# A two-layer transformer block: the next unit's h and layer norm moved into the running unit, and h computed with tokens on partitions

## The chip, the cores and the metric

The kernel runs on one core of a Trainium2 chip. Its time is the device time of one execution in microseconds; several executions are timed and the median is given. Five engines work beside each other, each in the order of its own program: TensorE (PE, matmuls into eight PSUM banks), VectorE (DVE), ScalarE (ACT), GpSimd (POOL) and SyncE (SP, which here only issues DMAs). They wait for one another through semaphores.

## The reference

`x` is 4 batches of 1024 tokens with 128 features. Four blocks follow, each added to `x` after a layer norm. Only the second, third and fourth are touched here:

```python
# block 2: a recurrence over the 4 batches (the time axis), 1024 tokens side by side
def step(c, xt):
    ft = sigmoid(xt @ wf.T + c @ uf.T + bf)
    it = sigmoid(xt @ wi.T + c @ ui.T + bi)
    gt = tanh(xt @ wc.T + c @ uc.T + bc)
    return ft * c + it * gt
c_final = scan(step, c0, x)
h = tanh(einsum('tbi,oi->tbo', x, wo) + c_final @ uo.T + bo)   # added to x
# block 3: chunked linear attention, 8 heads, features exp(y), exp(-y); then rmsnorm, @ Wo.T
# block 4: top-2 of 8 experts, each 128 -> 512 -> gelu -> 128
```

Block 1 is ordinary softmax attention with 16 heads. What matters of block 2 is its last line: the part with `c_final` is the same for all four batches of a token position, and only the part with `x` differs.

## The kernel before

The first some 640 us are block 1 and the recurrence, batch by batch. The rest is written out by hand in one list, `ORDER`, made by `unit_order`. Every engine walks through the same list and does its own part of each job, so the list sets the order on all engines at once. Its entries are (job, unit, half).

A **unit** is two batches times one half of their tokens (512 tokens each): `UNITS = ((0, 0), (2, 0), (0, 1), (2, 1))`, first batch and half of the tokens. A unit's two halves in the list (`.0` and `.1`) are its two batches. The jobs of a unit, in order:

- `hx`, `h`: PE makes h before the tanh in one bank for each batch, the part with x (`wh`) and then the part with the state (`uh`, `C2`); ACT applies tanh with the bias. Before the change, features stand on partitions, and `hT` turns the result back with PE before DVE adds it to x.
- `ln2`, `ln2a`: DVE computes the statistics and scales of the layer norm and normalises batch `.0` (`normalise`), ACT normalises batch `.1`.
- `x2T`, `qf`, `kf`, `v`, `kt`: PE turns the normed rows, projects q, k and v, and turns k; ACT evacuates each bank.
- `S`, `A..`, `O.`, `on.`: the states of the chunks, the masked products inside chunks, the outputs and their turn back. DVE masks `S` (L1247) and `A` (L1255), ACT copies `O` and `on`.
- `rms`, `rms2`, `onT`, `wo1`: the head norm on DVE, its turn and the output product, added to x by DVE. These, and everything after them, belong to unit n but are run while unit n+1 runs.
- `ln3`, `ln3n`, `x3T`, `gate`, `top2`, `top2n`, `pos`, `rows`: the layer norm for the experts, the gate, the choice of two experts, the place of each row in the experts' lists (a small product on PE whose result DVE turns into indices), and 16 indirect DMAs from POOL, which put the unit's rows into DRAM by expert.
- `list`, `tile`, `home`, `out`: DVE makes the list of expert tiles; SP loads each tile's weights and rows; PE turns the rows (`xT`), does the up product (L1750) and, one tile later, the down product (`dn`, L1735); DVE notes where rows come from (`home`) and scales results (`out`); POOL scatters them. Tiles 0 to 24 have 256 rows, 25 to 45 have 128.

PSUM banks are given out in the order of the list: banks 0, 1, 4 and 5 in turn for most jobs, the pairs (2, 3) and (6, 7) for `A..`. A job waits until the one that had its bank before has been read. So a bank whose reader stands late in its engine's queue holds up whatever comes four turns later on PE.

Of the kernel before, what the change touches and what calls it, by code (L numbers as in the profile page):

```python
# [148 lines left out]
def unit_order():  # L149
# [22 lines left out]
    put(0, "fig_f", "oT3", "fig_i", "fig_g", "hx.0", "hx.1")  # L172
    put(1, "attT")
    put(0, "recur", "h.0", "h.1", "hT.0", "hT.1")
    for n in range(len(UNITS)):
# [31 lines left out]
        if o >= 0:  # L207
            rows(o, 0, 1, 2, 3)
        if last:
            order.append(("list", 1, None))  # L210
# [8 lines left out]
    order.append(("out", 1, None))  # L219
# [32 lines left out]
ALONE = ("list", "rows", "home", "out", "ln2", "ln2a", "hx", "oT3", "ln3", "ln3n", "rms", "rms2", "top2", "top2n", "recur", "x1n")  # L252
# [61 lines left out]
def build(nc, x, w_qkvg, b_qkvg, qn_w, kn_w, w_o0, b_o0, w_gates, u_gates, b_gates, w_h, u_h, b_h, c_in,  # L314
          w_q1, w_k1, w_v1, w_o1, fm_q, fm_k, fb_q, fb_k, rms_w, w_g, w_1, b_1, w_2, b_2, consts, out):
    with ExitStack() as ctx:
# [127 lines left out]
        lead_squares = sem("lead_squares"); first_stored = sem("first_stored")  # L444


        with ExitStack() as part:
# [198 lines left out]
            def _(sp):  # L646
# [205 lines left out]
            def _(v):  # L852
# [468 lines left out]
            def _(act):  # L1321
# [89 lines left out]
                for job, u, a in ORDER:  # L1411
# [11 lines left out]
                    elif job == "h":  # L1423
                        copy(tag, hT[:, a], ACT.Tanh, bias=bh[:])
# [29 lines left out]
                    elif job == "onT":  # L1454
                        copy(tag, onT[:, a])
                    elif job == "ln3n":
                        act.wait_ge(scale3_ready, u + 1)
                        if u:
                            act.wait_ge(rows_placed, 16 * 2 * UT * u)
                        x = tiles_of(u)  # L1460
                        for t in range(HT):
# [8 lines left out]
            @block.tensor  # L1470
            def _(pe):
# [284 lines left out]
                for job, u, a in ORDER:  # L1756
# [9 lines left out]
                    elif job == "hx":  # L1766
                        h = 2 * (b0 + a) + hf
                        k = bank(f"h.{u}.{a}")
                        pe.matmul(ps[:, k], wh[:], xn1T[:, h * HN:(h + 1) * HN], start=True, stop=False)
# [10 lines left out]
                    elif job == "h":  # L1780
                        k, _ = at(tag)
                        pe.wait_ge(c_ready, 2 * B + hf)
                        pe.matmul(ps[:, k], uh[:], C2[:, hf * HN:(hf + 1) * HN], start=False, stop=True).then_inc(full[k], 1)
                    elif job == "hT":
                        was_read(f"h.{u}.{a}")
                        transposed(tag, lambda t: hT[:, a, t * P:(t + 1) * P])
# [167 lines left out]
```

## Time and profile before

| | |
|---|---|
| median of 3 runs | 1058.72 us (1058.41 to 1058.95) |
| the profiled execution's own time | 1059.59 us |
| its span in the profile | 1057.5 us |
| PE busy | 926.6 us, 88% of the span |
| ACT busy | 682.7 us, 65% |
| DVE busy | 486.2 us, 46% |
| POOL busy | 161.0 us, 15% |
| mean granted TensorE clock | 0.943 of full |

The profile is one execution. Busy times overlap; what ends the kernel is the chain of waits, of which 64% of the span is PE and 11% is DVE. In this profile the transposes that begin a unit (`x2T.0`) start at 662.30, 712.22, 766.08 and 820.97 us for units 0 to 3; the tiles' stretch begins with tile 1 at 876.20, and the last matmul is at 1032.6.

In the trace's rows a matmul of float32 operands is counted as two instructions, a transpose as one.

### The profile page before, as it was taken

Reading aid. Unit: us, or ns where it says so; the run is one execution under the profiler, and the core shown is the slowest. Engines: PE = TensorE matmul, PEld = TensorE weight load, DVE = VectorE, ACT = ScalarE, POOL = GpSimd, SP = SyncE. Lnnn points to the kernel's source line nnn. Section 1 sums busy time; section 2 is a strip of 40 time slices with the busy share of each in tenths; the row PEclk is TensorE's granted clock in tenths of the full one; section 3 lists DMA queues with packets and bytes.
Section 4 is the critical chain, followed back from the end, with each engine's and each line's share of the span. In section 5 each row is a group of like instructions: output and inputs, shape, how many; then the busy total and the mean of one; then the engine's idle time right before and its main releaser. Section 6 shows DMA issues by size and latency. Waiting matters only on the chain.

```text
span 1057.5 us, 19671 instructions
## 1 busy us (share of the span) xinstructions
PE 926.6 (88%) x6551; PEld 484.5 (46%) x6551; DVE 486.2 (46%) x1653; ACT 682.7 (65%) x959; POOL 161.0 (15%) x183
## 2 busy tenths in 40 slices
PE   3289999999999999999999997989798979899980
PEld 1123232333333333333332333667666668799880
DVE  6805325263453453463311325464848475633334
ACT  1078999888888888888888982433343435445560
POOL 3000000000000000000000020000060507577641
PEclk9589999999999999999999999899989889899995
DMA  5330321402302303313803300000010144468886
GB/s 161 76 104 2 118 95 71 142 2 90 122 0 92 119 0 108 103 46 102 254 26 102 109 1 1 1 1 2 1 43 2 42 153 137 152 205 274 271 267 241
DMA packets 65018, 101.44 MB, mean 96 GB/s; under 512 B 8093, under 2 KB 43812, under 8 KB 64936
## 3 DMA queue, kind: packets, MB, share of 16 engines
q1 hardware_dynamic: 59376, 90.50, 26.9%
q0 software_dynamic: 4320, 8.53, 2.3%
q10 hardware_dynamic: 1248, 1.45, 0.6%
q8 instruction: 43, 0.70, 0.3%
q14 instruction: 31, 0.25, 0.1%
HBM read 57.72 MB, written 47.86 MB: 100 GB/s over the span
## 4 chain that ended last, share of the span: by engine, by line
PE 64%; DVE 11%; ACT 9%; issue 8%; SPq 3%; DMA 3%; ACTq 1%; DVEq 0%; POOL 0%; POOLq 0%
PE ps L1619 17%; PE ps L1605 14%; ACT prob L1378 6%; PE ps L1750 4%; PE ps L1735 4%; PE ps L1795 3%; PE ps L1572 2%; PE ps L1569 2%; PE ps L1719 2%; PE ps L1714 2%; PE ps L1518 2%; PE ps L1830 2%; PE ps L1496 2%; DVE prob L1255 1%; DVE st L1131 1%
## 5 line engine op out<-in xcount | busy, mean ns | idle before, releaser
L1378 ACT ACTIVATE prob<-ps 128x1024 f32<-128x1024 f32 x512 | 495.7, 1022 | 109.8 <-PE ps L1605 102.6
L1619 PE MATMUL ps<-prob,V_st 128*32 128x512 f32 x2048 | 275.0, 609 | 0.0
L1605 PE MATMUL ps<-QK_st 32*128 32x512 f32 x1024 | 205.5, 500 | 27.5 <-ACT prob L1378 14.3
L1605 PEld LDWEIGHTS ps<-QK_st 32*128 32x128 f32 x1024 | 79.7, 183 | 174.9 <-ACT prob L1378 137.6
L779 POOL COPY V_st<-VG 128x256 f32<-128x256 f32 (+1 forms) x16 | 6.8, 430 | 552.7 <-PE ps L1619 538.0
L839 POOL DMA_INDIRECT yrows<-prob,home_int x71 | 70.4, 992 | 44.7 <-DVE home_int L1207 23.5
L831 POOL DMA_INDIRECT xrows<-xrow,idx x64 | 63.1, 986 | 84.2 <-DVE idx L1306 65.9
L1619 PEld LDWEIGHTS ps<-prob,V_st 128*32 128x32 f32 x2048 | 40.5, 108 | 63.2 <-issue 62.9
L1067 DVE RECIPROCAL rden<-ps 128x16 f32<-128x16 f32 x32 | 8.2, 255 | 124.2 <-PE ps L1661 124.2
L1255 DVE TENSOR_TENSOR prob<-ps,const_sb 128x512 f32<-128x512 f32 x64 | 39.7, 682 | 15.6 <-PE ps L1830 15.2
L921 DVE TENSOR_TENSOR front<-ps,bqkvg 128x256 f32<-128x256 f32 x28 | 11.8, 423 | 75.3 <-PE ps L1518 72.9
L1395 ACT ACTIVATE V_st<-ps 128x256 f32<-128x256 f32 (+1 forms) x46 | 15.2, 334 | 44.3 <-PE ps L1726 44.3
L1391 ACT ACTIVATE prob<-ps,fb 128x512 f32<-128x512 f32 x32 | 22.0, 687 | 29.5 <-PE ps L1795 29.5
L1750 PE MATMUL ps<-V_st,QK_st 128*128 128x256 f32 (+1 forms) x192 | 39.5, 352 | 0.0
L1407 ACT ACTIVATE XX<-ps,QK_st 128x256 f32<-128x256 f32 (+1 forms) x96 | 33.5, 423 | 9.1 <-PE ps L1750 9.0
L1496 PE MATMUL ps<-const_sb,front 128*128 128x128 f32 x92 | 16.1, 304 | 24.9 <-DVE front L310 13.3
L1735 PE MATMUL ps<-QK_st,XX 128*128 128x128 f32 x296 | 37.7, 279 | 0.0
L1735 PEld LDWEIGHTS ps<-QK_st,XX 128*128 128x128 f32 x296 | 37.0, 196 | 0.9
L1057 DVE COPY OT<-ps 128x512 f32<-128x512 f32 x32 | 22.0, 687 | 32.9 <-PE ps L1619 32.8
L1750 PEld LDWEIGHTS ps<-V_st,QK_st 128*128 128x128 f32 x192 | 31.7, 203 | 2.7
L1518 PEld LDWEIGHTS ps<-wqkvg,front 128*128 128x128 f32 x96 | 14.3, 188 | 40.2 <-issue 39.4
L1496 PEld LDWEIGHTS ps<-const_sb,front 128*128 128x128 f32 x92 | 10.8, 151 | 41.5 <-DMA bo<-in_b_o 13.3
(317 smaller groups left out, 1303.4 us busy)
## 6 DMA issues: line engine op xcount, KB each, us to landing
xrows<-pad SPq DMA_DIRECT2D x8, 2376.0 KB, 9.8
QK_st<-packed_weights SPq DMA_DIRECT2D x24, 578.0 KB, 4.6
QK_st<-qk_rows SPq DMA_DIRECT2D x124, 96.0 KB
front<-packed_weights SPq DMA_DIRECT2D x15, 578.0 KB, 4.5
qk_rows<-split SPq DMA_DIRECT2D x12, 512.0 KB, 3.4
packed_weights<-in_w SPq DMA_DIRECT2D x2, 2048.0 KB
prob<-yrows SPq DMA_DIRECT2D x8, 512.0 KB, 7.1
tg<-packed_weights SPq DMA_DIRECT2D x7, 578.0 KB, 4.7
```

Source lines behind the costliest of these rows:

```text
L831: pool.indirect_dma_start(xrows[:], bass.IndirectOffsetOnAxis(ap=idx[:, k, a * HT + t:a * HT + t + 1], axis=0), xrow[:, k, a, t], None).th ...
L839: pool.indirect_dma_start(yrows[:], bass.IndirectOffsetOnAxis(ap=home_int[:, s, t:t + 1], axis=0), ysb[:, s, t], None, bounds_check=2 * NT ...
L1255: v.tensor_tensor(Am[:, cp, 2 * jp + j].rearrange("p c g q -> p (c g) q"), ps[:, k].rearrange("p (m q) -> p m q", q=P), causal.unsqueeze(1 ...
L1378: act.activation(prob[:, n % PROBS], S[:, n % 2], ACT.Exp).then_inc(probs_ready, 1)
L1407: ins = act.activation(hid(i, f)[:, 0:rows_of(i)], ps[:, k, (f % 2) * MT:(f % 2) * MT + rows_of(i)], ACT.Gelu_apprx_tanh, bias=up_bias(i, f))
L1496: mm = pe.transpose(ps[:, k, t * P:(t + 1) * P], src(t), ident)
L1518: mm = pe.matmul(ps[:, k, cols], self.front["xnT"][:, u * P:(u + 1) * P], wqkvg[:, cols], start=True, stop=True)
L1605: mm = pe.matmul(S[:, n % 2, j], K_st[rows, i, kt * P:(kt + 1) * P], Q_st[rows, i, qh * HN:(qh + 1) * HN], start=True, stop=True)
L1619: mm = pe.matmul(O[VW * j:VW * (j + 1), qh], V_st[:, i, kt, j], prob[:, (2 * slot + j // 2) % PROBS, j % 2], start=(kt == 0), stop=(kt == ...
L1735: mm = pe.matmul(ps[:, k, t * D:(t + 1) * D], hid(i, f)[:, t * P:(t + 1) * P], down_of(i, f), start=(f == 0), stop=(f == FT - 1))
L1750: mm = pe.matmul(ps[:, k, (f % 2) * MT:(f % 2) * MT + rows_of(i)], up_of(i, f), xgT[:, i % 2, 0:rows_of(i)], start=True, stop=True)
L1795: pe.matmul(ps[:, k], (wqf if job[0] == "q" else wkf)[:, g * P:(g + 1) * P], xn2T[:, a], start=True, stop=True).then_inc(full[k], 1)
```

## The change

It does five things.

1. h has tokens on partitions from the start: the tokens' columns of `xn1T` are the stationary operand and `wh` the moving one, four matmuls of 128x128 for each batch instead of one of 128x512. `hT` goes away; DVE adds the tanh's result to x from SBUF (`hadd`).
2. The part with the state is computed once for the two units of a token half, with its bias, into `rest`, and added into each bank by matmuls with the identity. `rest` is made for unit 1 (first half of the tokens) and for unit 2 (second half, used by units 2 and 3). Unit 0 takes the state directly, and its bias row is added by a matmul with one row.
3. The list: h, `hadd`, `ln2` and `ln2a` of unit n+1 stand in the first half of unit n, before its `S.0`, instead of near the end of unit n. Unit n+1's `x2T` follows unit n's `on1.1` directly. `pos` and `rows` of unit n-1 stand after `x2T` of unit n+1.
4. For unit 3, DVE instead of ACT copies `onT` and `x3T`; tile 0 stands after `A11.1` instead of before `A10.1`; `list 0` stands before `S.0`, `list 1` after `rms2` of unit 3; `tile 9` stands before `pos` of unit 3.
5. One more DMA of 128 numbers loads the bias as a row.

```diff
-    put(0, "fig_f", "oT3", "fig_i", "fig_g", "hx.0", "hx.1")
+    put(0, "fig_f", "oT3", "fig_i", "fig_g")
     put(1, "attT")
-    put(0, "recur", "h.0", "h.1", "hT.0", "hT.1")
+    put(0, "hx.0", "hx.1", "recur", "h.0", "h.1", "hadd.0", "hadd.1", "ln2", "ln2a")
+    put(1, "proj", "x1n")
     for n in range(len(UNITS)):
...
+        put(n, "x2T.0", "x2T.1")
+        if n + 1 in REST_OF:
+            put(n + 1, "rest")
+        put(o - 1, "pos")
...
-        put(o, "rms", "rms2", "onT.0", "onT.1")
+        put(o, "rms", "rms2")
+        put(n + 1, "hx.0", "hx.1", "h.0", "h.1")
+        put(o, "onT.0", "onT.1")
+        put(n + 1, "hadd.0", "hadd.1", "ln2", "ln2a")
+        if last:
+            order.append(("list", 0, None))
...
-        put(n + 1, "hx.0", "hx.1", "h.0", "h.1")
-        put(n, "A10.1", "A11.1")
-        put(n + 1, "hT.0", "hT.1", "ln2")
-        put(o, "pos")
...
-                    if job == "hT":
-                        k = product(tag)
-                        v.tensor_tensor(X4, ps[:, k].rearrange("p (t d) -> p t d", t=HT), X4, ALU.add).then_inc(free[k], 1)
+                    if job == "hadd":
+                        was_read(f"h.{u}.{a}")
+                        s.go(v.tensor_tensor(X4, hrow[a].rearrange("p (t d) -> p t d", t=HT), X4, ALU.add))
...
+                    elif job in ("onT", "x3T") and u == len(UNITS) - 1:
+                        k = product(tag)
+                        v.tensor_copy((onT if job == "onT" else x3T)[:, a], ps[:, k]).then_inc(free[k], 1)
...
+                        for t in range(HT):
+                            src, w = (C2[:, hf * HN + t * P:hf * HN + (t + 1) * P], uh[:]) if u == 0 else (rest[:, t * P:(t + 1) * P], ident)
+                            mm = pe.matmul(ps[:, k, t * D:(t + 1) * D], src, w, start=False, stop=(t == HT - 1), skip_group_check=True)
```

How rows stand in the order of each engine (names are tile names, `xN` counts like rows):

**PE, second half of unit 1, from the copies `on0.0`, `on1.0` on.** `split` is turned by `on`, `XX<-wh` and `C,uh` are h of unit 2, `prob 128x128 x16` is `A`, `att` is h's turn or the normed rows' turn, `selb` is `pos`. Before:

```order
L1864 MATMUL ps<-const_sb,split 128x128 x8
L1769 MATMUL ps<-XX,wh 128x512 x2
L1783 MATMUL ps<-C,uh 128x512 x2
L1830 MATMUL ps<-prob 128x128 x16
L1714 MATMUL ps<-const_sb,att 128x128 x8
L1885 MATMUL ps<-selb,upto 128x64
```

and after the change:

```order
L1885 MATMUL ps<-const_sb,split 128x128 x8
L1851 MATMUL ps<-prob 128x128 x16
L1867 MATMUL ps<-prob,VG 128x128 x2
L1876 MATMUL ps<-prob,VG 32x128 x16
L1867 MATMUL ps<-prob,VG 128x128 x4
L1876 MATMUL ps<-prob,VG 32x128 x16
L1885 MATMUL ps<-const_sb,split 128x128 x8
L1722 MATMUL ps<-const_sb,att 128x128 x8
L1906 MATMUL ps<-selb,upto 128x64
```

The h of unit 2 has left this stretch; the last turn of unit 1 (`split`) is followed directly by `x2T` of unit 2 (`att`) and then by `pos` of unit 0.

**DVE, first half of unit 2.** `ones<-split,V_st` ends `rms2` of unit 1, `VG` is the evacuation of `S.0`, `prob` are the masks of `A`. Before:

```order
L287 SCALAR_TENSOR_TENSOR V_st<-V_st 128x64
L1264 TENSOR_TENSOR ones<-split,V_st 128x512 x2
L1247 TENSOR_TENSOR VG<-ps,const_sb 128x8x16 x3
L1255 TENSOR_TENSOR prob<-ps,const_sb 128x512 x4
L1268 TENSOR_TENSOR XX<-ps,XX 128x512 x2
```

and after, the end of the layer norm of unit 3 in the same place:

```order
L288 SCALAR_TENSOR_TENSOR w<-w 128x8
L1150 SCALAR_TENSOR_TENSOR w<-w 128x8
L1241 MEMSET st 128x1
L1156 TENSOR_SCALAR att<-XX,w 128x128 x4
L1250 TENSOR_TENSOR VG<-ps,const_sb 128x8x16 x3
L1258 TENSOR_TENSOR prob<-ps,const_sb 128x512 x4
```

Between `rms2` and the evacuation of `S.0` there are now `hadd.0`, `hadd.1` and the whole layer norm of the next unit.

**PE, second half of unit 3, where tile 0 comes in.** `wqkvg`, `bqkvg` and `G` are rows of tiles 0, 1 and 2, `V_st,QK_st` is an up product. Before:

```order
L1864 MATMUL ps<-const_sb,split 128x128 x8
L1726 MATMUL ps<-const_sb,wqkvg 128x128 x2
L1726 MATMUL ps<-const_sb,bqkvg 128x128 x2
L1750 MATMUL ps<-V_st,QK_st 128x256 x4
L1830 MATMUL ps<-prob 128x128 x16
L1885 MATMUL ps<-selb,upto 128x64
```

and after:

```order
L1885 MATMUL ps<-const_sb,split 128x128 x8
L1851 MATMUL ps<-prob 128x128 x16
L1734 MATMUL ps<-const_sb,wqkvg 128x128 x2
L1734 MATMUL ps<-const_sb,bqkvg 128x128 x2
L1758 MATMUL ps<-V_st,QK_st 128x256 x4
L1867 MATMUL ps<-prob,VG 128x128 x4
```

Tile 0's up product now stands between `A` and `O` of the second batch, and the `pos` that stood behind `A` has moved behind tile 1.

## Rows read from the trace of the kernel before

**Rows 1.** The page, part 1: busy us, share of the span, instructions.
```profile
PE 926.6 (88%) x6551; PEld 484.5 (46%) x6551; DVE 486.2 (46%) x1653; ACT 682.7 (65%) x959; POOL 161.0 (15%) x183
```

**Rows 2.** Timeline, PE: start us, us, instructions, in brackets the wait before and releaser.
```profile
662.30 1.97 PE L1714 MATMUL ps<-const_sb,att 128*128 128x128 f32 x8 [6.13 <-DVE att L1152]
...
712.22 1.97 PE L1714 MATMUL ps<-const_sb,att 128*128 128x128 f32 x8 [3.50 <-DVE att L1152]
...
765.61 0.67 PE L1864 MATMUL ps<-const_sb,split 128*128 128x128 f32 x4 [4.45 <-DVE taken L1303]
...
768.86 1.12 PE L1714 MATMUL ps<-const_sb,att 128*128 128x128 f32 x4 [1.73 <-ACT att L1429]
...
820.37 0.82 PE L1864 MATMUL ps<-const_sb,split 128*128 128x128 f32 x4 [4.01 <-DVE taken L1303]
...
823.76 1.11 PE L1714 MATMUL ps<-const_sb,att 128*128 128x128 f32 x4 [1.73 <-ACT att L1429]
```

**Rows 3.** Stages: busy us (count) of PE, PEld, DVE, ACT, POOL; granted clock; DMA.
```profile
713.00:718.00 5.00, 5.00 (x11) 2.64 (x10) 4.20 (x15) 2.04 (x4) 0.00 (x0) 0.50 0.01 3
724.00:740.00 16.00, 16.00 (x193) 13.00 (x193) 9.41 (x28) 4.32 (x7) 0.00 (x0) 1.00 0.01 3
```

**Rows 4.** Timeline, PE, units 1 and 2: the same products at different times.
```profile
714.03 3.78 PE L1795 MATMUL ps<-att,wqf 128*128 128x512 f32 x4
...
719.66 1.05 PE L1719 MATMUL ps<-wv,att 128*128 128x128 f32 x8
...
722.73 2.48 PE L1814 MATMUL ps<-VG,att 128*128 128x256 f32 x15 [0.27 <-issue]
...
726.90 1.98 PE L1795 MATMUL ps<-att,wqf 128*128 128x512 f32 x4
...
769.77 3.44 PE L1795 MATMUL ps<-att,wqf 128*128 128x512 f32 x4
```

**Rows 5.** Timeline, PE, h of unit 0 after the last step of the recurrence.
```profile
650.37 3.49 PE L1783 MATMUL ps<-C,uh 128*128 128x512 f32 x4 [2.71 <-DVE C L994]
```

**Rows 6.** Timeline, DVE: layer norm, head norm, masks, and one list of tiles.
```profile
706.03 1.64 DVE L1131 BATCH_NORM_STATS2 st<-XX 128x6 f32<-128x128 f32 x8
...
712.09 1.21 DVE L1259 TENSOR_REDUCE V_st<-ones 128x64 f32<-128x1024 f32 x1
...
716.36 1.29 DVE L1264 TENSOR_TENSOR ones<-split,V_st 128x512 f32<-128x512 f32 x2
...
726.44 2.48 DVE L1255 TENSOR_TENSOR prob<-ps,const_sb 128x512 f32<-128x512 f32 x4
...
873.49 0.16 DVE L1167 SCALAR_TENSOR_TENSOR tiles_int<-taken,round_up 128x8 int32<-128x8 f32 x1
...
877.03 0.17 DVE L1188 TENSOR_TENSOR done<-done,tiles 128x8 f32<-128x8 f32 x1
```

**Rows 7.** Timeline, PE, unit 3: the turns of tiles 0 and 1.
```profile
863.31 0.69 PE L1726 MATMUL ps<-const_sb,wqkvg 128*128 128x128 f32 x2 [3.06 <-DMA wqkvg<-xrows]
865.13 0.69 PE L1726 MATMUL ps<-const_sb,bqkvg 128*128 128x128 f32 x2 [1.14 <-DMA bqkvg<-xrows]
```

**Rows 8.** Timeline, PE, tiles 6 to 9: `x3T.1`, `pos` of unit 3, up product of tile 9.
```profile
907.04 1.09 PE L1714 MATMUL ps<-const_sb,xrow 128*128 128x128 f32 x4 [2.25 <-ACT ones L1391]
...
921.35 0.20 PE L1885 MATMUL ps<-selb,upto 128*128 128x64 bf16 x1 [1.83 <-DVE selb L1294]
...
922.83 3.38 PE L1750 MATMUL ps<-V_st,front 128*128 128x256 f32 x8
```

**Rows 9.** Timeline, POOL: first and last of the 16 indirect DMAs of unit 2.
```profile
874.36 1.00 POOL L831 DMA_INDIRECT xrows<-xrow,idx  x1 [19.03 <-DVE idx L1306]
...
893.92 0.96 POOL L831 DMA_INDIRECT xrows<-xrow,idx  x1 [0.30 <-issue]
```

**Rows 10.** Timeline, SP's queue: the load of tile 17's rows.
```profile
947.19 0.38 SPq L743 DMA_DIRECT2D bqkvg<-xrows  x1
```

**Rows 11.** Timeline, PE: the turn of tile 17's rows.
```profile
955.72 0.38 PE L1726 MATMUL ps<-const_sb,bqkvg 128*128 128x128 f32 x2
```

More of the change, by code:

```diff
@@ L122 @@
 UNITS = ((0, 0), (2, 0), (0, 1), (2, 1))
+REST_OF = (1, 2)
 def full_tiles(units):
@@ L197, in unit_order @@
         put(o, "x3T.0", "x3T.1", "gate")
-        put(n, "on0.0", "on1.0")
-        put(o, "top2", "top2n")
+        put(n, "on0.0", "on1.0", "A10.1", "A11.1")
         if last:
@@ L202, in unit_order @@
             tile(0)
-        put(n + 1, "hx.0", "hx.1", "h.0", "h.1")
-        put(n, "A10.1", "A11.1")
-        put(n + 1, "hT.0", "hT.1", "ln2")
-        put(o, "pos")
[L207 to L210, printed above, removed]
+        put(o, "top2", "top2n")
         put(n, "O0.1", "O1.1", "on0.1", "on1.1")
@@ L213, in unit_order @@
     order.append(("home", 1, None))
+    put(o, "pos")
+    rows(o, 0, 1, 2, 3)
     put(n, "rms")
@@ L218, in unit_order @@
     put(n, "rms2")
-    order.append(("out", 1, None))
+    order.extend((("list", 1, None), ("out", 1, None)))
     tile(3)
@@ L238, in unit_order @@
     fetch(9)
+    tile(9)
     put(n, "pos")
     rows(n, 0, 1, 2, 3)
-    tile(9)
     order.append(("list", 2, None))
@@ L251 @@
 ORDER = unit_order()
-ALONE = ("list", "rows", "home", "out", "ln2", "ln2a", "hx", "oT3", "ln3", "ln3n", "rms", "rms2", "top2", "top2n", "recur", "x1n")
+ALONE = ("list", "rows", "home", "out", "ln2", "ln2a", "hx", "hadd", "oT3", "ln3", "ln3n", "rms", "rms2", "top2", "top2n", "recur", "x1n")
 class Banks:
@@ L1423, in _ @@
                     elif job == "h":
-                        copy(tag, hT[:, a], ACT.Tanh, bias=bh[:])
+                        copy(tag, hrow[a], ACT.Tanh)
+                    elif job == "rest":
+                        copy(tag, rest, ACT.Identity, bias=bh[:])
                     elif job == "ln2a":
@@ L1453, in _ @@
                             act.activation(st_act[:], fb[:, 0:1], ACT.Copy).then_inc(squared1, 2)
-                    elif job == "onT":
+                    elif job == "onT" and u < len(UNITS) - 1:
                         copy(tag, onT[:, a])
@@ L1463, in _ @@
                         ins.then_inc(xn3_act, 1)
-                    elif job == "x3T":
+                    elif job == "x3T" and u < len(UNITS) - 1:
                         copy(tag, x3T[:, a])
@@ L1768, in _ @@
                         k = bank(f"h.{u}.{a}")
-                        pe.matmul(ps[:, k], wh[:], xn1T[:, h * HN:(h + 1) * HN], start=True, stop=False)
+                        if u == 0:
+                            pe.wait_ge(row_loaded, 16)
+                            pe.matmul(ps[:, k].rearrange("p (t d) -> p t d", t=HT), causal[0:1], bh_row.unsqueeze(1).to_broadcast([1, HT, D]), start=True, stop=False,
+                                      skip_group_check=True)
+                        for t in range(HT):
+                            pe.matmul(ps[:, k, t * D:(t + 1) * D], xn1T[:, h * HN + t * P:h * HN + (t + 1) * P], wh[:], start=(u > 0 and t == 0), stop=False,
+                                      skip_group_check=True)
+                    elif job == "rest":
+                        k = bank(tag)
+                        pe.wait_ge(c_ready, 2 * B + hf)
+                        pe.matmul(ps[:, k], uh[:], C2[:, hf * HN:(hf + 1) * HN], start=True, stop=True).then_inc(full[k], 1)
                     elif job.startswith("fig_"):
@@ L1781, in _ @@
                         k, _ = at(tag)
[L1782 to L1786, printed above, removed]
+                        if u == 0:
+                            pe.wait_ge(c_ready, 2 * B + hf)
+                        else:
+                            was_read(f"rest.{max(r for r in REST_OF if r <= u)}.None")
+                        for t in range(HT):
+                            src, w = (C2[:, hf * HN + t * P:hf * HN + (t + 1) * P], uh[:]) if u == 0 else (rest[:, t * P:(t + 1) * P], ident)
+                            mm = pe.matmul(ps[:, k, t * D:(t + 1) * D], src, w, start=False, stop=(t == HT - 1), skip_group_check=True)
+                        mm.then_inc(full[k], 1)
                     elif job == "x2T":
```

20 lines of the change are left out of this document (9 added, 11 removed).

## The prediction

> **What bounds the kernel now.** I read the page first: PE is busy for 88% of the span [rows 1], so time can only come from PE's waits, from its clock, or from fewer matmuls. The stretch before 640 us is not touched. In the timeline of PE after it I looked for bracketed waits. There is one in front of each unit [rows 2]: 6.13 us before unit 0's `x2T`, 3.50 before unit 1's, 4.45 and 1.73 around unit 2's, 4.01 and 1.73 around unit 3's. The reader is to see who releases them: `att L1152` is DVE's normalisation, `taken L1303` is DVE's part of `pos`, which stands behind that layer norm in DVE's order, and `att L1429` is ACT's half of the layer norm. So each unit waits for its own layer norm, which the list puts off until the unit before has done nearly everything.
>
> Then the clock. Behind such a wait PE runs at half of full, 0.50 or 1.2 GHz, for some 6 us, and at 1.00 or 2.4 GHz in the stretch that follows [rows 3]. The price is in rows 4: the same two projections take 3.78 or 3.44 us behind a wait and 1.98 later on. Each wait thus costs itself and about 2 to 3 us more.
>
> **What the change gives back, term by term.**
>
> *Unit 0, 3.2 us.* After the last recurrence step (650.3) stand h at half clock (3.49 us, [rows 5]), ACT, a turn of 0.6 us and DVE's sum. Now the turn is gone, `attT` of the other half no longer stands before the step on DVE (0.7 us less there), and the new `hx` (two bias rows and eight 128x128 matmuls, 3.5 us) fills the wait of 2.71 [rows 5], so the clock should stay up. h starts 0.9 us earlier and takes 1.8 instead of 3.5, and 0.6 of turn falls away: 0.9 + 1.7 + 0.6.
>
> *Start of unit 1, 6.5 us:* the wait of 3.50 [rows 2], and the clock: 1.97 for eight turns against about 1.05 for eight instructions of that size, 3.78 against 1.98 [rows 2, 4], and some 0.3 in the next product.
>
> *Start of unit 2, 8.2 us:* 4.45 + 1.73 [rows 2], and the clock, 3.44 − 1.98 [rows 4] and 0.6 for the second turn (1.12 where full clock needs 0.5, [rows 2]).
>
> *Start of unit 3, 7.6 us:* 4.01 + 1.73 [rows 2], and 1.9 of clock as at unit 2.
>
> *Unit 3, 4.2 us:* tile 0 and tile 1 wait 3.06 and 1.14 for their rows [rows 7]. `list 0` now stands a third of a unit earlier, before `S.0`, and the rows of unit 1 are placed by some 26 us into unit 3, while the tiles' turns come at about 40.
>
> *Fewer matmuls, 1.0 us.* hx and h of a unit were four times 0.86, and four turns of two batches 0.92. Four 128x128 matmuls take 0.89 by the start-to-start of rows 4 (eight instructions, 719.66 to 720.55), so hx and h stay as they are: −0.9 of turn in three units, +0.86 for two `rest`. The Trainium skill, Perfetto Trace Analysis, section Matmuls, speaks against this part: larger matmuls are more efficient than smaller ones. The rows give it 0.03 us for each of the 16 that are split, 0.5 us in all at most, so the sum would be half a microsecond worse by the rule.
>
> *Tiles, 5.3 us.* With tile 9 ahead of `pos` of unit 3, its up product runs while DVE chooses: the wait of 1.83 goes, and the half clock behind it (3.38 against about 1.9) 1.5 [rows 8]. `x3T.1` of unit 3 waited 2.25 for ACT [rows 8]; with the copy on DVE I take half of it and half of its clock, 2.0.
>
> Together 36.0.
>
> **What it costs.**
>
> *`S.0` waits for the next layer norm.* I count unit 1 from its first turn, at full clock. PE: turns 0.9, `rest` 0.9, projections 3.6, v and k's turn 1.8, hx and h 3.6, `onT` 0.9, so `S.0` starts at 11.6, and with 4.2 for `S.0` and the first `A` (722.73 to 726.90, [rows 4]) the second batch's projections start at 15.8. Three of them take 2.7; the fourth takes the bank of `S.0`, at 18.5. DVE: `rms` and `rms2` are over by about 7.3; h.1 is there at 10.7, tanh and sum take it to 12.4, and the layer norm takes 6.1 (706.03 to 712.09, [rows 6]), so `S.0` is read from 18.5 to 19.6. PE waits 1.1 us. In unit 2 it is the same. In unit 0 `x1T` and the gates stand before h, DVE reads `S.0` at 29.3 and PE is there at 27.2: 2.1, and 1.1 more at `A11.1`, whose bank waits for masks of 0.62 each [rows 6] that are all late by then; the longer h of unit 0's `rest` at half clock adds 0.9. Together 6.3. Nothing else is queued on DVE behind the layer norm that PE needs sooner; on ACT `ln2a` stands before the projections' exps, which start at about 19 instead of 17 and catch up because four banks hold them.
>
> *Unit 3's `onT`, 1.4.* No h stands before it there, PE is at 6.8, and DVE reaches the first half of `on` at 8.2 (end of `top2n`, `pos` 1.2, `rms` and `rms2` 5.6 from 712.09 to the end of 716.36 + 1.29 less one half, [rows 6]).
>
> *Tile 0 in its new place, 3.1.* Its turn takes bank 7 behind `A11.1`, whose mask DVE gives 1.3 late; the two turns wait 0.6 for ACT; and `O0.1` takes the bank of the first up product, behind two gelus and their table, 1.2. Before, `A`, `pos` and `O` covered that.
>
> *Tiles 1 to 4, 6.1.* DVE has `pos` 1.2 and the reduce 1.4 before `out 0`, so the down product of tile 1 waits 1.6. Then `rms2` 4.2, `list 1` 3.7 (873.49 to 877.20, [rows 6]) and `out 1` 0.9 stand before the copy of `onT.0`, which ACT did before. PE has turned it at about 14 us after tile 1's start, DVE copies it at 18, and `onT.1` needs the same bank: 3.6, less 0.8 that it waited for ACT, and 1.7 of clock, since a wait of 3.50 brought half clock before [rows 2, 3].
>
> *Tile 17, 1.5.* Its rows are loaded at 947.19 [rows 10], when unit 3's are placed; with the 4.1 us that tile 0's load took they are there at 951.3, and PE comes at 955.72 [rows 11], so 4.4 to spare. `pos` now comes 2.0 later after tile 8, and PE 3.9 sooner: 1.5 short.
>
> Together 18.4.
>
> *No cost:* the bias row is one DMA of 512 bytes long before its use; `hadd` reads SBUF in the same 0.7 as `hT`'s sum; `pos` in front of `qf0` needs its `selb` at about 0.9 to 1.4 us into the unit, when PE has done the turns.
>
> **The sum.** 36.0 − 18.4 = 17.6. 1059.6 for the profiled execution gives 1042.0; the median of the runs is 0.9 below that execution, so 1041 us. From the small-row tiles on (985 us) SP issues two DMAs in 2.3 us a tile and sets the pace, which moves with the rest.
>
> **The rivals.**
>
> *A. The added waits are hidden.* If DVE's chain is shorter than I lay it, `S.0` (6.3), tile 0 (3.1) and half of tiles 1 to 4 cost nothing: 12 less, 1029. For it: all are differences of 1 to 3 us between two long sums. Against it: DVE already has 36 us of work in a unit of 54, and now in one of 47.
>
> *B. The new waits bring half clock.* About 1.5 us for each (1.98 to 3.44, [rows 4]) in units 0, 1 and 2 and once more at tile 0: 6 more, 1047. For it: before, half clock followed the short waits around `x3T` and the gate too. Against it: the matmuls on both sides of the new waits are dense. The Trainium skill, TensorE: Matmul & The Clock Gate, section on HAM oscillation, says that idle gaps between bursts bring the half clock back each time; by that rule the waits I accept inside the units are dearer than themselves, 1047 as here. Rows 2 and 3 agree for the waits of 3.5 us and more.
>
> *C. Row placement binds the tiles.* POOL needs 20.5 us for 16 indirect DMAs [rows 9]. `ln3n` of unit 3 must wait until unit 2's rows are out, and has about 2 us to spare where it had 6; tile 17 has nothing. If `pos` of unit 2 comes 4 us later than I think, both slip: 1046.
>
> *D. Slower.* `pos` and `rows` of unit n−1 now come after `x2T` of unit n+1, so the 16 DMAs run from 4 to 26 us into that unit, and the normalisation of `ln3n`, at about 32, overwrites their source and must wait. From a start at 10 us on, each microsecond falls on DVE and PE in units 2 and 3 and before the tiles. To eat 17.6 us it must be 6 us late beyond that in each of the three, so 12 us after the turns, or the placement must take twice its 20.5 us. Then 1061. Against it: the placement's rows in the trace are regular.
>
> **Chances.** Forecast 0.55 (its own range 1036 to 1045), A 0.14, B 0.14, C 0.11, D 0.03, no change 0.03, when parts of B to D meet. The range 1030 to 1051 takes in A, B and C and leaves out D, no change, and the ends. What this kernel's measurement can tell from no change is about 0.2%, 2.1 us: faster 0.94, same 0.03, slower 0.03.
>
> **What would show it.** In the profile after, the turns `x2T` of units 1 to 3 follow the turns of `on1.1` with no wait and at clock 1.00, near 708.6, 756 and 803.5; unit 0's start near 659. The fourth projection of the second batch shows a wait of 1 to 2 us released by DVE's evacuation of `VG`. Tile 1 starts near 854. `onT.1` of unit 3 waits some 3.6 for a DVE copy. The prediction is wrong if half clock appears inside a unit's first half, if `ln3n` shows a wait for `xrows`, or if units last over 50 us.

## The result, and the profile after

The changed kernel takes **1041.92 us** (median of 4 runs, 1041.31 to 1042.47), the kernel before 1058.57 us beside it (1057.91 to 1058.95). The ratio is 0.9843, with a 95% interval of 0.9826 to 0.9860. The forecast was 1041, its range 1030 to 1051.

The profiled execution has a span of 1040.7 us (1057.5 before), with a mean granted clock of 0.956 (0.943 before). The page, part 1, of the changed kernel, for [rows 1]:

```profile
PE 919.9 (88%) x6623; PEld 488.8 (47%) x6623; DVE 488.9 (47%) x1657; ACT 680.1 (65%) x957; POOL 160.3 (15%) x183
```

The timeline of PE in units 0 to 3 of the changed kernel, for [rows 2]. Its lines have moved: L1722 are the turns, L1816 the projections, L1727 the products by tile (the gate and `wo1` among them), L1851 is `A`:

```profile
658.20 1.97 PE L1722 MATMUL ps<-const_sb,att 128*128 128x128 f32 x8 [6.69 <-DVE att L1156]
...
685.85 1.13 PE L1816 MATMUL ps<-att,wkf 128*128 128x512 f32 x2 [1.61 <-DVE VG L1252]
...
706.57 1.04 PE L1722 MATMUL ps<-const_sb,att 128*128 128x128 f32 x8
...
713.56 1.95 PE L1782 MATMUL ps<-wh,XX 128*128 128x128 f32 x16
715.35 1.95 PE L1806 MATMUL ps<-const_sb,att_static 128*128 128x128 f32 x16
717.13 1.04 PE L1722 MATMUL ps<-const_sb,ones 128*128 128x128 f32 x8
...
725.69 1.12 PE L1816 MATMUL ps<-att,wkf 128*128 128x512 f32 x2 [0.74 <-DVE VG L1252]
...
741.29 0.63 PE L1722 MATMUL ps<-const_sb,xrow 128*128 128x128 f32 x4 [0.56 <-ACT split L1397]
742.25 1.92 PE L1727 MATMUL ps<-wg,ones 128*128 128x8 f32 x16 [0.33 <-ACT ones L1397]
744.03 1.94 PE L1885 MATMUL ps<-const_sb,split 128*128 128x128 f32 x8
745.90 3.10 PE L1851 MATMUL ps<-prob 32*128 32x128 f32 x32
...
756.39 1.04 PE L1722 MATMUL ps<-const_sb,att 128*128 128x128 f32 x8
...
775.40 1.12 PE L1816 MATMUL ps<-att,wkf 128*128 128x512 f32 x2 [0.85 <-DVE VG L1250]
...
805.12 1.04 PE L1722 MATMUL ps<-const_sb,att 128*128 128x128 f32 x8
```

The waits of 3.50, 4.45 and 4.01 us in front of units 1 to 3 are gone: `x2T` follows at once and takes 1.04 us, the time of full clock, where in unit 1 it took 1.97. The new waits for the evacuation of `S.0` are there (1.61, 0.74, 0.85). What the reader should not pass over is the part from 741 on. After the short waits around `x3T` and the gate, `on` takes 1.94 and `A10.1` 3.10; at full clock they take 1.04 and 1.72, as the rows of `fill` further down show. The stages of that stretch (columns as in rows 3):

```profile
735.50:744.00 8.50, 7.50 (x84) 6.53 (x73) 7.14 (x33) 3.58 (x8) 1.17 (x2) 1.00 0.01 2
744.50:754.00 9.50, 9.50 (x87) 8.02 (x88) 5.82 (x11) 1.92 (x5) 0.00 (x0) 0.50 0.01 2
```

PE is busy for all of the second stretch and runs at 0.50 (1.2 GHz). In the kernel before, the same place of unit 1 has this stage, with full clock on both sides of it:

```profile
749.20:752.50 3.30, 3.30 (x5) 1.33 (x4) 3.20 (x5) 0.50 (x2) 0.00 (x0) 0.51 0.00 0
```

The timeline of PE from tile 0 on (L1734 are the tiles' turns, L1743 and L1758 the down and up products), for [rows 7, 8]:

```profile
844.41 0.66 PE L1734 MATMUL ps<-const_sb,wqkvg 128*128 128x128 f32 x2 [1.63 <-DVE prob L1258]
845.63 0.66 PE L1734 MATMUL ps<-const_sb,bqkvg 128*128 128x128 f32 x2 [0.56 <-ACT V_st L1401]
...
850.27 1.16 PE L1867 MATMUL ps<-prob,VG 128*128 128x128 f32 x8 [0.56 <-ACT XX L1413]
...
855.75 0.38 PE L1734 MATMUL ps<-const_sb,G 128*128 128x128 f32 x2
855.97 1.89 PE L1758 MATMUL ps<-V_st,QK_st 128*128 128x256 f32 x8
...
863.46 2.02 PE L1743 MATMUL ps<-QK_st,XX 128*128 128x128 f32 x16 [1.60 <-DVE prob L1203]
...
872.90 0.63 PE L1722 MATMUL ps<-const_sb,ones 128*128 128x128 f32 x4 [3.25 <-DVE ones L1271]
...
873.59 3.44 PE L1758 MATMUL ps<-V_st,front 128*128 128x256 f32 x8
...
891.46 0.63 PE L1722 MATMUL ps<-const_sb,xrow 128*128 128x128 f32 x4 [0.96 <-DVE ones L1271]
...
913.25 2.02 PE L1743 MATMUL ps<-front,XX 128*128 128x128 f32 x16 [1.47 <-DVE prob L1203]
...
937.47 0.44 PE L1734 MATMUL ps<-const_sb,G 128*128 128x128 f32 x2 [1.31 <-DMA G<-xrows]
941.23 0.44 PE L1734 MATMUL ps<-const_sb,rr 128*128 128x128 f32 x2 [1.59 <-DMA rr<-xrows]
```

Where the 16.8 us of the profiled execution come from, by differences of starts (before and after from the traces, the forecast from its marks and terms; for unit 3 to tile 1 it goes by 856.3, the time that its terms give for tile 1, and for the end it had no term):

| stretch | before | forecast | after | won |
|---|---|---|---|---|
| to `x2T` of unit 0 | 662.3 | 659 | 658.2 | 4.1 |
| unit 0 | 49.9 | 49.6 | 48.4 | 1.5 |
| unit 1 | 53.9 | 47.4 | 49.8 | 4.0 |
| unit 2 | 54.9 | 47.5 | 48.7 | 6.2 |
| unit 3 to tile 1 | 55.2 | 52.8 | 50.6 | 4.6 |
| tile 1 to the last matmul | 156.4 | 158.7 | 159.2 | -2.8 |
| last matmul to the end | 24.9 | 24.9 | 25.8 | -0.8 |

### The profile page after: what moved, and what is told of

The parts are those of the page before. It is cut to its first block, busy times and chain, and to the rows that moved or that the text cites. A ratio compares the mean times of both kernels' runs of the same rounds, so it can differ in the third digit from the quotient of the medians.

```text
span 1040.7 us, 19811 instructions
## 1 busy us (share of the span) xinstructions
PE 919.9 (88%) x6623; PEld 488.8 (47%) x6623; DVE 488.9 (47%) x1657; ACT 680.1 (65%) x957; POOL 160.3 (15%) x183
## 4 chain that ended last, share of the span: by engine, by line
PE 61%; DVE 12%; ACT 10%; issue 8%; DMA 4%; SPq 2%; ACTq 1%; DVEq 0%; POOL 0%; POOLq 0%
PE ps L1627 18%; PE ps L1613 14%; ACT prob L1384 6%; PE ps L1758 3%; PE ps L1743 3%; PE ps L1580 2%; PE ps L1727 2%; PE ps L1577 2%; PE ps L1851 2%; PE ps L1816 2%; PE ps L1504 2%; PE ps L1526 2%; DMA rr<-xrows 1%; DVE st L1135 1%; PE ps L1722 1%
## 5 line engine op out<-in xcount | busy, mean ns | idle before, releaser
L1743 PE MATMUL ps<-QK_st,XX 128*128 128x128 f32 x296 | 37.0, 275 | 1.6 <-DVE prob L1203 1.6
L1758 PE MATMUL ps<-V_st,QK_st 128*128 128x256 f32 (+1 forms) x192 | 38.1, 343 | 0.0
L1743 PEld LDWEIGHTS ps<-QK_st,XX 128*128 128x128 f32 x296 | 35.8, 192 | 2.5 <-issue 2.0
L1851 PE MATMUL ps<-prob 32*128 32x128 f32 x512 | 32.0, 310 | 0.0
L1758 PEld LDWEIGHTS ps<-V_st,QK_st 128*128 128x128 f32 x192 | 30.5, 197 | 2.4
```

Of the source, the lines that this page charges most:

```text
L1743: mm = pe.matmul(ps[:, k, t * D:(t + 1) * D], hid(i, f)[:, t * P:(t + 1) * P], down_of(i, f), start=(f == 0), stop=(f == FT - 1))
L1758: mm = pe.matmul(ps[:, k, (f % 2) * MT:(f % 2) * MT + rows_of(i)], up_of(i, f), xgT[:, i % 2, 0:rows_of(i)], start=True, stop=True)
L1851: mm = pe.matmul(ps[:, ks[j], at_col:at_col + P], Kf[rows, a, g, cols], Qf[rows, a, g, cols], start=True, stop=True)
```

## The experiments

Each kernel differs from the changed one by the edit shown. Each ratio is to the kernel before, timed beside it; the changed kernel's is 0.9843 [0.9826, 0.9860].

### The form without the order: form_alone

`unit_order` is that of the kernel before, with `hT` replaced by `hadd` and `rest` behind `x2T`; ACT copies `onT` and `x3T` as before. So parts 3 and 4 of the change are both undone here, and "the order" below means the two together.

> The order of work of the kernel before, with h computed in its new form (tokens on partitions, the state part once for two units, no turn back). My theory: nearly all of the 16.6 us comes from where the next unit's h and layer norm stand, and the form gives only the turn: the units' layer norms end about 1 us earlier and PE's waits before x2T of units 1 to 3 stay at 3 to 5 us with half clock behind them; 3 to 5 us faster than before in all, 1054 to 1056. Behind the gate h's matmuls stand in place of the small ones, so the half clock there should last 3 to 4 us as it did before and not 7 to 10 as it does after the change. The rival, that the form carries half of the gain, gives 1050 or less.

Measured: 1060.13 us, ratio 1.0019 [1.0003, 1.0036]. Nothing is won. PE's timeline:

```profile
649.55 0.60 PE L1504 MATMUL ps<-const_sb,front 128*128 128x128 f32 x4
652.86 3.49 PE L1806 MATMUL ps<-uh,C 128*128 128x128 f32 x16 [2.71 <-DVE C L1001]
...
713.78 1.97 PE L1722 MATMUL ps<-const_sb,att 128*128 128x128 f32 x8 [4.27 <-DVE att L1159]
```

I expected 3 to 5 us. Two things stood against it. The turn saved on PE becomes wait: 4.27 in place of 3.50, since the layer norm doesn't end sooner. And in unit 0 the two bias rows (1.05 us each from start to start) and `hx` stand on PE in front of `attT`'s turn (649.55), whose copy DVE makes ahead of the recurrence's last step; h starts at 652.86 where it was at 650.37 [rows 5]. The last part of the expectation held: behind the gate of unit 1 the clock is at half for 3.4 us, as before the change.

### The order without the form: order_alone

```
-        put(n + 1, "hadd.0", "hadd.1", "ln2", "ln2a")
+        put(n + 1, "hT.0", "hT.1", "ln2", "ln2a")
...
+                        pe.matmul(ps[:, k], wh[:], xn1T[:, h * HN:(h + 1) * HN], start=True, stop=False)
```

The tanh's result goes to the same two buffers and is turned from there; there is no `rest` and no bias row.

> The changed order, with h in its old form (128x512 matmuls with features on partitions, then turned, both matmuls for every unit). My theory: three turns of 0.9 us come back, the two rest products (0.9 each) go, and the layer norm starts about 1.5 us later, so that PE waits for the evacuation of S.0 some 1 to 1.5 us longer in units 0, 1 and 2; with 1 us at the start of unit 0 that is 4 to 6 us over the changed kernel: 1046 to 1048. x2T of units 1 to 3 still follow on1.1 with no wait. The rival, that the form carries half of the gain, gives 1050 or more.

Measured: 1046.52 us, ratio 0.9892 [0.9876, 0.9908]. The order brings 1.1% by itself, and the form, worth nothing alone, brings another 0.5% on top of it, about 5 us. PE's timeline of unit 1 shows how:

```profile
715.00 1.88 PE L1775 MATMUL ps<-XX,wh 128*128 128x512 f32 x4
716.72 1.88 PE L1793 MATMUL ps<-C,uh 128*128 128x512 f32 x4
718.43 1.04 PE L1720 MATMUL ps<-const_sb,ones 128*128 128x128 f32 x8
719.30 0.60 PE L1720 MATMUL ps<-const_sb,attT 128*128 128x128 f32 x4
...
728.32 1.12 PE L1805 MATMUL ps<-att,wkf 128*128 128x512 f32 x2 [1.21 <-DVE VG L1250]
```

The turn costs 0.9 for its two batches (the first from 719.30 on), and the later layer norm makes the wait for `S.0` 1.21 in place of 0.74 (1.49 in place of 0.85 in unit 2; in unit 0 it is shorter, 1.05 in place of 1.61). Once PE no longer waits for the layer norm at the unit's end, its own work counts. hx and h take 3.43 here (715.00 to 718.43) and 3.57 as sixteen smaller matmuls (713.56 to 717.13 in the changed kernel).

### S.0 ahead of the next layer norm: s_first and s_first_act

```
-        put(n + 1, "hadd.0", "hadd.1", "ln2", "ln2a")
         put(n, "S.0", "A00.0", "A01.0")
+        put(n + 1, "hadd.0", "hadd.1", "ln2", "ln2a")
```

> The changed kernel, with the next unit's h sum and layer norm on DVE and ACT behind S.0, A00.0 and A01.0 in place of ahead of them. If the prediction's cost was real and its place is right, the waits of 1.61, 0.74 and 0.85 us before the fourth projection go and nothing takes their place: 3.2 us, 1038.7. The rival: DVE has the same work, so the wait moves to the next product that DVE reads (A10.0 or wo1) and PE gains less than 1 us: 1041 to 1042.

Measured: 1067.46 us, ratio 1.0088 [1.0075, 1.0102]: 25 us worse than the changed kernel, which neither theory had. ACT's timeline in unit 0, and then PE's:

```profile
690.02 1.65 ACT L1437 ACTIVATE att<-XX,w 128x128 f32<-128x128 f32 x4 [11.71 <-DVE st L1241]
691.58 2.39 ACT L1397 ACTIVATE prob<-ps,fb 128x512 f32<-128x512 f32 x4
```

```profile
692.30 2.08 PE L1727 MATMUL ps<-wv,att 128*128 128x128 f32 x8 [6.99 <-ACT prob L1397]
```

`ln2a` stands in ACT's queue ahead of the exps that empty the projections' four banks, and it waits for scales that DVE now has 6 us later. So the next kernel moves `ln2a` behind the second batch's projections and turns, and leaves the rest of the edit.

> The run before with S.0 first lost 25.5 us against the changed kernel: PE waited 6.99, 6.99 and 7.08 us for ACT's exps of the second batch's projections. Theory: ACT's half of the next layer norm (ln2a) stood ahead of those exps and had itself to wait for DVE's scales, which now came after S.0 and the masks. Here S.0, A00.0 and A01.0 are first on DVE as there, and ln2a moves behind the second batch's projections and turns on ACT. Then the waits of 7 us go, and those of 1.61, 0.74 and 0.85 us on S.0 too; DVE's layer norm (7.6 us with the sums) now stands ahead of A10.0's masks and wo1, which may come 1 to 2 us late in units 1 and 2: 1039 to 1041. The rival, that the 7 us came from DVE's order itself, gives 1060 or more again.

Measured: 1049.8 us, ratio 0.9926 [0.9900, 0.9952]. The three waits of 7 us are gone, so `ln2a`'s place in ACT's queue was their cause. But `O0.0` now waits for masks (the largest, in unit 0, PE's timeline; 1.49 and 1.14 in units 1 and 2):

```profile
697.15 1.08 PE L1877 MATMUL ps<-prob,VG 128*32 128x128 f32 x32 [4.02 <-DVE prob L1259]
```

The edit loses 8 us. DVE has the same work in any order, and being late at `S.0` (3.2 us of waits in all) is cheaper than at either place tried here.

### What brings half clock behind the gate: fill, o_first, on_first

`fill` makes both edits below, `o_first` only the first, `on_first` only the second.

```
-        put(o, "ln3", "ln3n")
+        put(o, "ln3")
+        put(n, "O0.0", "O1.0")
+        put(o, "ln3n")
...
-        put(n, "O0.0", "O1.0", "S.1", "A00.1", "A01.1")
-        put(o, "x3T.0", "x3T.1", "gate")
-        put(n, "on0.0", "on1.0", "A10.1", "A11.1")
+        put(n, "S.1", "A00.1", "A01.1")
+        put(o, "x3T.0", "x3T.1")
+        put(n, "on0.0", "on1.0")
+        put(o, "gate")
+        put(n, "A10.1", "A11.1")
```

> The changed kernel, with ln3n moved behind O0.0 and O1.0 (so that ACT takes their banks before its half of that layer norm) and on0.0 and on1.0 ahead of the gate. The waits in front of x3T.1 (0.56, 0.51, 0.52) and the gate (0.33 each), and some 0.17 in front of x3T.0, go: 3.2 us. On the half clock behind them (9.7, 6.7 and 10.3 us long in units 1, 2 and 3) two theories differ. P, the waits bring it: it goes with them, which gives back about 4.6, 3.1 and 1.4 us more, 1030 in all. G, the gate's 16 narrow matmuls bring it, or anything else that stays: the clock stays at half there and the kernel takes about 1038.5.

Measured: 1032.04 us, ratio **0.9760** [0.9744, 0.9776]. The clock stays up in units 1 and 2, which take 44.0 and 44.4 us in place of 49.8 and 48.7. A stage of unit 1, and three rows of PE's timeline in it:

```profile
742.00:750.00 8.00, 7.99 (x131) 6.97 (x129) 6.04 (x12) 2.53 (x8) 0.04 (x1) 1.00 0.01 2
```

```profile
741.28 1.04 PE L1889 MATMUL ps<-const_sb,split 128*128 128x128 f32 x8
742.15 1.85 PE L1731 MATMUL ps<-wg,ones 128*128 128x8 f32 x16
743.93 1.72 PE L1855 MATMUL ps<-prob 32*128 32x128 f32 x32
```

The gate is still there, so its narrow matmuls alone don't bring half clock. The two halves of the edit:

> Half of the edit of the run that filled the gate's waits: the changed kernel with ln3n behind O0.0 and O1.0 alone, the gate where it was. The wait of 0.5 us in front of x3T.1 goes in units 1 to 3, that of 0.33 in front of the gate stays. If one short wait ahead of the gate is enough for half clock behind it, the clock still falls there and only 2 us are won: 1039.5 to 1041. If it takes both waits, the clock stays up and nearly all of the 10 us come: 1032 to 1034.

Measured: 1038.81 us, ratio 0.9797 [0.9781, 0.9813]. PE's timeline and a stage of unit 1:

```profile
740.53 1.31 PE L1724 MATMUL ps<-const_sb,xrow 128*128 128x128 f32 x8
741.97 1.92 PE L1729 MATMUL ps<-wg,ones 128*128 128x8 f32 x16
...
744.87 3.10 PE L1853 MATMUL ps<-prob 32*128 32x128 f32 x32
```

```profile
745.00:751.00 6.00, 6.00 (x69) 5.08 (x69) 3.96 (x8) 0.63 (x3) 0.00 (x0) 0.50 0.00 0
```

> The other half of it: the changed kernel with on0.0 and on1.0 ahead of the gate, ln3n where it was. The wait of 0.33 in front of the gate goes, that of 0.5 in front of x3T.1 stays. By the first theory (one short wait is enough) the clock still falls in units 1 to 3: 1040.5 to 1041.5. By the second (both are needed) it stays up: 1033 to 1035. If only one of the two halves keeps the clock, that names the wait that matters.

Measured: 1032.9 us, ratio 0.9759 [0.9741, 0.9776], the same as both halves together. PE's timeline and a stage of unit 1:

```profile
742.69 0.63 PE L1724 MATMUL ps<-const_sb,xrow 128*128 128x128 f32 x4 [0.57 <-ACT split L1399]
743.17 1.06 PE L1887 MATMUL ps<-const_sb,split 128*128 128x128 f32 x8
744.07 1.85 PE L1729 MATMUL ps<-wg,ones 128*128 128x8 f32 x16
```

```profile
744.00:752.00 8.00, 7.91 (x131) 6.89 (x128) 5.45 (x10) 2.52 (x8) 0.00 (x0) 1.00 0.02 4
```

In `o_first` hardly a wait is left (none listed in unit 1, 0.18 and 0.19 at the gate in units 2 and 3) and the clock falls all the same. In `on_first` the wait of 0.57 stays, `on`'s eight full transposes stand between `x3T` and the gate, and the clock stays up. So neither the waits alone nor the gate alone do it. What the two kernels with half clock have (the changed one and `o_first`), and the two without it have not, is `x3T` and the gate side by side. Whether the 0.1 to 0.3 us between those two or the thin work in a row decides isn't settled. Nor are `on`'s transposes between them a sure remedy: in the two kernels of the last experiment below they stand there too, and in unit 2 the clock falls all the same, some 2 us behind the gate.

### The terms of the tiles: list_late, tile9_back, tile0_late

```
# list_late
-    order.extend((("list", 1, None), ("out", 1, None)))
+    order.append(("out", 1, None))
...
     put(n, "wo1.0", "wo1.1")
+    order.append(("list", 1, None))
# tile9_back
-    tile(9)
     put(n, "pos")
     rows(n, 0, 1, 2, 3)
+    tile(9)
# tile0_late
-            tile(0)
...
         put(n, "O0.1", "O1.1", "on0.1", "on1.1")
+    tile(0)
```

> The changed kernel, with list 1 (3.7 us of DVE) behind wo1 of unit 3 in place of ahead of out 1 and the copies of onT. If the list in front of the copy is what onT.1 waits for (3.25 us, and 1.7 us of half clock behind it), that goes: 4 to 5 us, 1037 to 1038. The rival: the tiles further on are bound by the loads of their rows or by SP, or the layer norm of unit 3 comes late behind the list, and less than 1.5 us of it reaches the end: 1040.5 to 1042.

Measured: 1042.35 us, ratio 0.9852 [0.9825, 0.9879], no gain. PE's timeline:

```profile
871.10 0.63 PE L1724 MATMUL ps<-const_sb,ones 128*128 128x128 f32 x4 [0.88 <-DVE ones L1273]
...
886.78 2.67 PE L1745 MATMUL ps<-tg,XX 128*128 128x128 f32 x16 [2.75 <-DVE prob L1205]
```

Most of what `onT.1` waited for was the list: 3.25 became 0.88, and the turn of tile 6 comes 4.1 us sooner, counted from tile 1. In its new place the list delays `out`, a down product waits 2.75 and the clock falls behind it, and by tile 8's turn all of it is given back.

> The changed kernel, with tile 9 behind pos and the rows of unit 3 again, as before the change. By the prediction the wait of 1.83 us and 1.5 us of half clock come back (3.3), while pos and so the rows of unit 3 come about 2 us earlier, which takes off up to 2 of the 3.1 us that tiles 17 and 18 wait for their rows, and the wait of 1.47 us in front of the down product of tile 9 goes: 1042 to 1044. The rival, that the placement of rows is what binds there, gives 1040.5 or less.

Measured: 1040.99 us, ratio 0.9847 [0.9819, 0.9874]: no difference that can be told. In the trace both sides are there. `pos` waits 2.53 on PE again, while the waits for rows of tiles 18 and 19 (1.31 and 1.59) and the 1.47 before a down product (tile 10's; the expectation gave it to tile 9) are gone. From tile 1 to the last matmul it takes 160.3 us against 159.2.

> The changed kernel, with tile 0 behind on1.1 of unit 3, directly ahead of tile 1. Tile 0's turns wait 1.63 and 0.56 us now, O0.1 0.56, and its up product runs at half clock (3.62 in place of 1.89): 4.5 us in all. If these belong to its place, they go, but for 1.3 us that O0.1 must then wait for the masks of A11.1, and 0.5 for ACT's first gelu table in front of tile 1: 1039. The rival: they only move, since the half clock comes from the gate ahead of it and the gelus must be done somewhere: 1041.5 to 1043.

Measured: 1042.36 us, ratio 0.9851 [0.9823, 0.9879]: the rival. Tile 1 comes 2.3 us earlier, counted from `x2T` of unit 3; 0.9 of it are left at the last matmul.

### Both kernels beaten: fill_s and fill_s_tile0

```
+        put(n + 1, "hadd.0", "hadd.1")
         put(n, "S.0")
+        put(n + 1, "ln2")
         put(n, "A00.0", "A01.0")
         put(n, *per_half(1, *FRONT1[1:]))
+        put(n + 1, "ln2a")
```

> The run that filled the gate's waits (1032.0), and in addition DVE takes S.0 between the next unit's h sums and its layer norm (in place of behind the layer norm; the masks of A00 and A01 stay behind it), and ACT's half ln2a stands behind the second batch's projections and turns. If what lost time in the two runs before with S.0 first was the place of ln2a on ACT (7 us) and of the masks (4.02, 1.49, 1.14 us in front of O0.0), neither is in the way here: the waits of 1.61, 0.74 and 0.84 us before the fourth projection go, and at most 1 us comes back at A10.0 of unit 0: 1029 to 1030. The rival: the chain from h to A10's masks on DVE is as long in any order, and the wait moves to O0.0: 1032 or more.

Measured: 1032.88 us, ratio 0.9745 [0.9732, 0.9758], not to be told from `fill`. The waits for `S.0` are gone in all units, but in unit 0 `A10.0` waits, and the clock falls right there (3.24 for what takes 1.72 at full clock), which costs unit 0 3.4 us (51.7 against 48.4). PE's timeline:

```profile
688.61 3.24 PE L1858 MATMUL ps<-prob 32*128 32x128 f32 x32 [1.34 <-DVE prob L1265]
```

The execution profiled here was the slowest of the five (1035.62), but `fill_s_tile0`, profiled at its median, has the same in unit 0: a wait of 1.35 and 3.12 for the same product. Both are also at half clock for 3.4 us in unit 2, behind the gate, where `fill` is not. The stages of `fill_s` there, first from the end of `on` over the gate to `A10.1`, then what follows:

```profile
788.00:791.50 3.50, 3.50 (x48) 3.48 (x48) 1.55 (x3) 1.89 (x6) 0.52 (x1) 1.00 0.02 5
792.50:795.50 3.00, 3.00 (x39) 2.57 (x38) 2.93 (x7) 0.00 (x0) 0.00 (x0) 0.50 0.00 0
```

From 786.62, where PE waited 0.21, to there no wait is listed. What brings this half clock isn't shown.

> The run above, and in addition tile 0 behind on1.1 of unit 3. In the trace of that edit alone, the stretch from x2T of unit 3 to the last matmul was 0.9 us shorter than in the changed kernel, which its timing could not tell from nothing. Here the masks of A11.1 are 2.10 us late for tile 0's turn, so it should give 1 to 2 us: 1027.5 to 1029. The rival: it is nothing, since the wait moves to O0.1 and to the down product of tile 1: the same as the run above.

Measured: 1030.09 us, ratio 0.9725 [0.9711, 0.9739]. It is the fastest; its interval overlaps that of `fill_s`, so what tile 0 adds isn't shown. By the ratios it is 1.2% faster than the changed kernel, and `fill` alone 0.8%.

## Why the prediction came out right

**The start of units 1 to 3, right.** Waits of 3.50, 4.45 + 1.73 and 4.01 + 1.73 [rows 2] and the half clock behind them went. They are gone in `order_alone` too and still there in `form_alone`, so the order did it. The marks for `x2T` were 708.6, 756 and 803.5; measured 706.57, 756.39 and 805.12. In units 2 and 3 a wait of 0.44 for ACT and `pos` is left in front of `qf0`.

**Unit 0, 4.1 for 3.2.** h runs at full clock as forecast. But of the eleven profiles taken here with the same program up to that point (the changed kernel and all the variants of its order but the first two), `x2T` of unit 0 starts anywhere from 658.2 to 660.5, so 0.9 is within what one execution says.

**`S.0` behind the layer norm, 6.3, mis-sized.** The place, the releaser and the order of size were right (1.1 forecast in units 1 and 2, 0.74 and 0.85 measured; 2.1 in unit 0, 1.61 measured). Of the 1.1 at `A11.1` 0.6 came, with no wait listed (its product starts at 699.30 and the next at 701.53, where 1.65 is usual), and `rest` of unit 0 cost its 0.9 at half clock. The sum measured is 4.7.

**What was left out: half clock behind the gate.** The step "I count unit 1 ... at full clock" held for the first half only. Before, the clock also fell behind the gate, for some 3.4 us (749.2 to 752.5 at 0.51), and hx and h of 128x512 stood there. After, small matmuls stand there and it stays at 0.50 from 744.5 to 754 in unit 1, and for some 7 us in unit 2. That is 1.4 on `A10.1` alone in unit 1. Before, the stretch lasted 3.4 us in both units; now it lasts 10.2 and 6.8, which at half clock costs 3.4 and 1.7 us more and is more than the 2.4 and 1.2 by which units 1 and 2 took longer than forecast. That h's place matters to it isn't isolated: no run moved h alone. For it: in `before` and `form_alone`, where h stands behind the gate, the stretch is 3.4 us in unit 1 and 3.4 or none in unit 2; in the eight traces with h ahead of it and `x3T` beside the gate it is 3.4 to 10.2 in both, and in 14 of these 16 places 6.8 or more. But the length also differs from run to run: in unit 1 3.4, 6.8 and 10.2 us in three kernels with the same program up to there (`tile0_late`, `tile9_back`, the changed one).

**The sum, in part luck.** Forecast and measured span differ by 0.8 us (1039.9 and 1040.7), but the table's stretches miss on both sides: 2.4, 1.2, 0.5 and 0.9 us too long in units 1 and 2, in the tiles and at the end, and 0.8, 1.2 and 2.2 too short before unit 0, in unit 0 and in unit 3. So the half clock that was left out is hidden in the total, in part by costs that were set too high (`S.0` by 1.6, unit 3's `onT` by 0.9).

**Unit 3 and tile 0.** The waits of 3.06 and 1.14 for rows of tiles 0 and 1 [rows 7] went. `onT.0`'s wait was 0.49 for 1.4. Tile 0's place had the three waits named (1.63, 0.56, 0.56 for 1.3, 0.6, 1.2). The mark of 854 for tile 1 did not follow from the prediction's own terms: 36.0 less 18.4, without the tiles' 5.3, 6.1 and 1.5, is 19.9, and 876.2 less 19.9 is 856.3. Measured 855.75.

**Tiles 1 to 4, 6.1, right in size:** 1.60, 3.25 and 1.55 of clock (3.44 for 1.89); from tile 2's turn to tile 6's, 25.9 us against 19.7, so 6.3. **Up to tile 9, 5.3:** from there to tile 10's turn 20.2 against 26.7, so 6.5. **Tile 17, 1.5:** 2.9, on tiles 18 and 19, with 1.47 at tile 10's down product. By starts, 3.1 were lost from tile 10's turn on. That the terms were right doesn't make them levers: `list_late` took most of the 3.25 away and gained nothing at the end.

**Fewer matmuls, 1.0, not told apart.** By the form's part in `order_alone` the turn counts as said. For the sixteen smaller matmuls of hx and h of a unit the rows give 3.57 us (713.56 to 717.13) against 3.43, so the rule of the Trainium skill, Perfetto Trace Analysis, section Matmuls, that larger matmuls are more efficient, holds here with 0.14 us a unit.

**The rivals.** A falls: the waits were there. B had half clock inside the units, but in the wrong place and from the wrong cause. PE stays at 1.00 across the new waits of 0.74 to 1.61 us, and falls at the gate. There the half clock that rows 2 and 3 show behind waits of 3.5 us and more was carried over to waits of 1 to 2 us between dense matmuls, for which no row stood. The Trainium skill, TensorE: Matmul & The Clock Gate, section "A second HAM failure mode: psum-queue depth-cycling", tells of another kernel in which frequent short idle spells between groups of matmuls made the clock swing. The changed kernel's gate, with waits of 0.56 and 0.33 us, agrees with it; `o_first`, where the clock falls with 0.19 or less, and `S.0` do not. In `fill_s` and `fill_s_tile0` the clock fell behind a wait of 1.34 and 1.35 us in front of the thin `A10.0`. C: rows bind tiles 18 and 19 by 2.9 us, no more. D falls: the indirect DMAs of unit 1's rows end near 828.8 and the layer norm that overwrites their source starts writing at 833.5 with no wait.

## What to carry to other kernels

A part of a change can be worth nothing alone and something beside another: saved matmuls here paid only once PE no longer waited for the other engine, so test them in a two by two table. In one list that all engines walk, moving a job for one engine moves it for all: what cost most in `s_first` (1067.46 us against 1049.8) was the place of ACT's half of the job. And read the clock in every stretch, not only behind the waits to be removed: the largest gain found beyond the change itself, 0.8%, was the place of one small product.

## What the runs showed of the hardware

- The granted clock fell to 0.50 for 9.5 us of unbroken PE work behind eight turns and sixteen matmuls of 128x8 with waits of 0.56 and 0.33; with hardly a wait (`o_first`) as well; and, in `on_first`, not at all behind the gate with eight full 128x128 transposes between the two and a wait of 0.57 kept. In `fill_s` and `fill_s_tile0`, with the same transposes between them, it fell for 3.4 us in unit 2 all the same.
- The length of such a stretch differed between executions of the same program from 3.4 to some 10 us, and unit 1 took 46.7, 48.2 and 49.8 us in them. One profile can't size an edit of 1 or 2 us here; the timed ratios, at ±0.15 to 0.3%, hardly can.
